# Four graph layers on one core: the issue orders of the first and last period rewritten for every engine

**Profiler page.** How to read it: one execution, slowest core, us unless ns; L and a number is a source line. 1 busy time by engine, 2 the same in 40 slices (tenths; PEclk the granted TensorE clock), 3 DMA queues, 4 the chain that set the end, 5 groups by cost and what they waited for, 6 DMA issues and landing times.

```text
span 2307.3 us, 43017 instructions
## 1 busy us (share of the span) xinstructions
PE 2236.8 (97%) x14084; PEld 2001.9 (87%) x14084; DVE 1708.2 (74%) x3673; ACT 1358.1 (59%) x3122; POOL 1055.6 (46%) x1369
## 2 busy tenths in 40 slices
...
GB/s 169 180 71 100 47 95 83 71 92 59 98 61 79 83 71 93 58 99 67 74 92 61 92 60 97 78 68 91 58 100 61 84 82 73 92 59 95 24 15 19
...
## 3 DMA queue, kind: packets, MB, share of 16 engines
...
## 4 chain that ended last, share of the span: by engine, by line
PE 87%; DVE 4%; issue 2%; DMA 2%; POOL 2%; SPq 1%; ACT 1%; ACTq 0%; DVEq 0%; POOLq 0%
PE ps L1103 28%; PE ps L1104 27%; PE ps L1105 27%; PE ps L1215 1%; DVE y L1004 1%; PE ps L1274 1%; PE ps L1266 1%; SPq L554 1%; POOL sq_sum L691 1%; DVE h_lo L1010 1%; PE ps L1171 1%; DVE blocks L957 1%; DMA v_b<-in_L_gnn_b 1%; DVE sq_sum L1074 0%; PE ps L1160 0%
## 5 line engine op out<-in xcount | busy, mean ns | idle before, releaser
L1103 PE MATMUL ps<-adj_hi,h_hi 128*128 128x512 f32 x1536 | 619.1, 403 | 32.3 <-DVE h_lo L1010 30.7
L1105 PE MATMUL ps<-adj_hi,h_lo 128*128 128x512 f32 x1536 | 607.1, 395 | 0.0
L1104 PE MATMUL ps<-adj_lo,h_hi 128*128 128x512 f32 x1536 | 607.0, 395 | 0.0
L691 POOL TENSOR_TENSOR sq_sum<-sq_sum,sq 128x256 f32<-128x256 f32 x384 | 323.6, 843 | 255.5 <-ACT sq L824 239.7
L1103 PEld LDWEIGHTS ps<-adj_hi,h_hi 128*128 128x128 f32 x1536 | 289.8, 189 | 85.7 <-DVE h_lo L1010 36.3
L1105 PEld LDWEIGHTS ps<-adj_hi,h_lo 128*128 128x128 f32 x1536 | 289.0, 188 | 70.4
L1104 PEld LDWEIGHTS ps<-adj_lo,h_hi 128*128 128x128 f32 x1536 | 289.8, 189 | 47.0
L824 ACT ACTIVATE sq<-ps,b_col 128x256 f32<-128x256 f32 x512 | 214.3, 471 | 154.6 <-PE ps L1105 57.3
L1103 PE MATMUL ps<-ac_hi,w_hi 128*128 128x256 f32 x1024 | 289.8, 283 | 4.8 <-DVE ac_lo L1063 4.2
L1103 PE MATMUL ps<-w_hi,act_hi 128*128 128x256 f32 x1024 | 291.3, 285 | 1.6 <-DVE tail L1094 1.6
L1105 PE MATMUL ps<-w_hi,act_lo 128*128 128x256 f32 x1024 | 288.9, 282 | 0.0
...
## 6 DMA issues: line engine op xcount, KB each, us to landing
plain<-in_adj SPq DMA_DIRECT2D x256, 256.0 KB, 2.7
blocks<-in_adj SPq DMA_DIRECT2D x1024, 64.0 KB, 2.3
...
```

The costliest lines, as they stand in the source:

```text
L691: nc.gpsimd.tensor_tensor(sq_sum[:, :], sq_sum[:, :], sq[:, q, :], ALU.add).then_inc(sum_ok, 1)
L1103: nc.tensor.matmul(o, w_hi, m_hi, start=start, stop=False, skip_group_check=skip)
L1104: nc.tensor.matmul(o, w_hi, m_lo, start=False, stop=False, skip_group_check=skip)
L1105: return nc.tensor.matmul(o, w_lo, m_hi, start=False, stop=stop, skip_group_check=skip)
```

**Starting point.**

| what | value |
|---|---|
| median of three runs | 2306.59 us |
| the profiled execution's own time | 2309.39 us |
| its span in the profile | 2307.3 us |
| PE busy | 2236.8 us (97%) |
| DVE, ACT, POOL busy | 1708.2, 1358.1, 1055.6 us |
| PE busy in 0 to 20, 20 to 40, 40 to 60, 60 to 80, 80 to 100 us | 0.00, 17.00, 20.00, 19.69, 5.58 us |
| PE busy in 100 to 400 us | 285.51 us of 300 |
| PE busy in 400 to 2000 us | 1588.82 us of 1600 |
| PE busy in 2000 to 2280 and 2280 to 2308 us | 278.03 of 280, 22.21 of 28 us |
| granted clock of PE in 80 to 100 us, over the core | 0.58, 0.995 |

**Task.**

```python
# layer 0: five groups of the first 25 nodes, two normalised graph convolutions each
h = relu(layernorm(x))
fused = 0
for g, idx in enumerate(GROUPS):
    A = adj[idx, idx] + eye;  norm_adj = dinv * A * dinv
    s = relu(norm_adj @ (h[idx] @ W1[g]) + b1[g])
    o = relu(norm_adj @ (s @ W2[g]) + b2[g])
    fused[idx] += softmax(fusion_w)[g] * o
x = x + fused
# layer 1
h = relu(layernorm(x));  x = x + adj @ (h @ weight) + bias
# layer 2
h = relu(layernorm(x));  hn = (adj / (rowsum(adj) + EPS)) @ h
x = x + relu(concat(h, hn) @ weight + bias)
# layer 3
h = relu(layernorm(x));  agg = epsilon * h + adj @ h
u = silu(rmsnorm(agg @ W1 + b1) * rms_weight);  x = x + u @ W2 + b2
```

**Modification.** Only the text of the tables FIRST and LAST differs. Each engine has the same set of steps before and after, and the steps, their waits and the steady table ORDER are as before. What moves within the first 100 us, and an excerpt of the end:

```diff
         FIRST = {
             "sp": """
-                plain.0@0 vx.0@0 vident@0 vx.1@0 plain.1@0 vmask.0@0 vmask.1@0 stage.0@0 ld.0@0 ld.1@0 vw.0@0 plain.2@0 vw.1@0
-                ld.2@0 stage.1@0 plain.3@0 ld.3@0 ld.4@0 plain.4@0 vw.2@0 ld.5@0 plain.5@0 vstore.0@0 vw.3@0 stage.2@0 vw.4@0
-                vacc@0 plain.6@0 ld.6@0 load_x.0@0 ld.7@0 plain.7@0 stage.3@0 ld.8@0 plain.8@0 load_first@0 vstore.1@0 ld.9@0
-                plain.9@0 load_x.1@0 ld.10@0 ld.11@0 plain.10@0 ld.12@0 plain.11@0 ld.13@0 plain.12@0 ld.14@0 ld.15@0
+                plain.0@0 vx.0@0 vx.1@0 vmask.1@0 plain.1@0 vmask.0@0 vident@0 stage.0@0 ld.0@0 vw.0@0 plain.2@0 vw.1@0 ld.1@0
+                ld.2@0 ld.3@0 plain.3@0 load_x.0@0 stage.1@0 plain.4@0 vw.2@0 ld.4@0 plain.5@0 vstore.0@0 vw.3@0 vacc@0
+                stage.2@0 vw.4@0 ld.5@0 ld.6@0 plain.6@0 stage.3@0 ld.7@0 ld.8@0 plain.7@0 load_first@0 load_x.1@0 vstore.1@0
+                plain.8@0 ld.9@0 ld.10@0 plain.9@0 ld.11@0 plain.10@0 ld.12@0 plain.11@0 ld.13@0 ld.14@0 plain.12@0 ld.15@0
...
             "pool": """
-                vrs.0@0 vrs.1@0 vpow.0@0 vvectors@0 vb2@0 vpow.1@0 vectors@0 rstd.1.0@0 rstd.1.1@0 prepare@0 xb.0@0 xb.1@0
+                vrs.0@0 vrs.1@0 vpow.0@0 vvectors@0 vb2@0 vpow.1@0 vectors@0 rstd.1.0@0 prepare@0 xb.0@0 xb.1@0 xb.2@0
...
             "dve": """
-                vstat.0@0 vstat.1@0 vdeg.0@0 vh.0@0 vnorm.0@0 turn.0@0 vdeg.1@0 vh.1@0 vnorm.1@0 turn.1@0 vmax@0 vfuse@0
-                adj_lo.0@0 vs2.0.0@0 vs2.0.1@0 vs2.0.2@0 turn.2@0 adj_lo.1@0 vs2.0.3@0 vres.0.0@0 turn.3@0 vres.0.1@0
...
-                vres.3.0@0 vres.3.1@0 vs2.4.0@0 turn.6@0 adj_lo.5@0 vs2.4.1@0 vres.4.0@0 vres.4.1@0 turn.7@0 adj_lo.6@0
-                turn.8@0 bn.1.0@0 bn.1.2@0 aggr.1.0@0 aggr.1.2@0 w_lo.3@0 norm.1.0@0 adj_lo.7@0 h_lo.1.0@0 turn.9@0 norm.1.1@0
+                vstat.0@0 vstat.1@0 vdeg.0@0 vh.0@0 vnorm.0@0 vdeg.1@0 turn.0@0 vh.1@0 vnorm.1@0 vmax@0 turn.1@0 vs2.0.0@0
+                vs2.0.1@0 vs2.0.2@0 vfuse@0 adj_lo.0@0 turn.2@0 vs2.0.3@0 vres.0.0@0 vres.0.1@0 vres.0.2@0 adj_lo.1@0
...
+                turn.6@0 vres.3.1@0 adj_lo.5@0 vs2.4.0@0 adj_lo.6@0 vs2.4.1@0 vres.4.0@0 vres.4.1@0 w_lo.3@0 turn.7@0 bn.1.0@0
+                bn.1.2@0 aggr.1.0@0 aggr.1.2@0 bn.1.4@0 turn.8@0 norm.1.0@0 norm.1.1@0 h_lo.1.0@0 adj_lo.7@0 bn.1.6@0
...
             "pe": """
-                agg2.1.0@0 agg1.1.0.0@0 agg2.1.1@0 agg1.1.0.1@0 agg2.1.2@0 agg2.1.3@0 agg2.1.4@0 agg2.1.5@0 agg2.1.6@0
+                agg2.1.0@0 agg2.1.1@0 agg1.1.0.0@0 agg1.1.0.1@0 agg2.1.2@0 agg2.1.3@0 agg2.1.4@0 agg2.1.5@0 agg2.1.6@0
...
         LAST = {
             "sp": """
-                store.3@2 store.0@1 store.1@1 store.2@1 store.3@1
+                store.3@2 store.2@1 store.0@1 store.1@1 store.3@1
             """,
...
             "pe": """
-                down.2.1@1 bcast.3@1 down.2.2@1 down.2.3@1 down.3.0@1 down.3.1@1 down.3.2@1 down.3.3@1
+                bcast.3@1 down.2.3@1 down.3.0@1 down.3.1@1 down.3.2@1 down.3.3@1
             """,
```

More of the change, by code:

```diff
@@ L308, in gnn_stack @@
[L308 to L311, removed]
@@ new lines, in gnn_stack @@
+                plain.8@0 ld.9@0 ld.10@0 plain.9@0 ld.11@0 plain.10@0 ld.12@0 plain.11@0 ld.13@0 ld.14@0 plain.12@0 ld.15@0
+                plain.13@0 ld.0@1 plain.14@0 plain.15@0 plain.0@1 plain.1@1 ld.1@1 plain.2@1 plain.3@1 ld.2@1 plain.4@1
+                plain.5@1 plain.6@1 ld.3@1 plain.7@1 plain.8@1 plain.9@1 load_x.0@1 load_first@1 plain.10@1 ld.4@1 ld.5@1
+                ld.6@1 load_x.1@1 ld.7@1 ld.8@1 plain.11@1 ld.9@1 ld.10@1 plain.12@1 ld.11@1 ld.12@1 ld.13@1 plain.13@1
+                ld.14@1 ld.15@1 plain.14@1 plain.15@1 plain.0@2 plain.1@2 ld.0@2 ld.1@2 ld.2@2 plain.2@2 plain.3@2 plain.4@2
@@ L314, in gnn_stack @@
+                store.0@0 plain.5@2 plain.6@2 store.1@0 plain.7@2 plain.8@2 ld.3@2 load_first@2 load_x.0@2 plain.9@2 ld.4@2
+                ld.5@2 ld.6@2 plain.10@2 ld.7@2 ld.8@2 ld.9@2 ld.10@2 store.2@0
             """,
             "pool": """
-                vrs.0@0 vrs.1@0 vpow.0@0 vvectors@0 vb2@0 vpow.1@0 vectors@0 rstd.1.0@0 rstd.1.1@0 prepare@0 xb.0@0 xb.1@0
-                xb.2@0 xb.3@0 rstd.2.0@0 hs.0@0 xb.4@0 xb.5@0 xb.6@0 xb.7@0 rstd.2.1@0 hs.1@0 hs.2@0 hs.3@0 fsum.0@0
-                rstd.3.0@0 fsum.1@0 fsum.2@0 tail.0@0 tail.1@0 fsum.3@0 fsum.4@0 tail.2@0 rstd.3.1@0 tail.3@0 fsum.5@0
@@ L319, in gnn_stack @@
[L319 to L323, removed]
@@ L324, in gnn_stack @@
-                rstd.1.0@2 tail.5@1 sum.0.2@1 sum.0.3@1 rms.0@1 tail.6@1 xb.0@2 tail.7@1 xb.1@2 rstd.1.1@2 sum.1.0@1 sum.1.1@1
-                sum.1.2@1
+                vrs.0@0 vrs.1@0 vpow.0@0 vvectors@0 vb2@0 vpow.1@0 vectors@0 rstd.1.0@0 prepare@0 xb.0@0 xb.1@0 xb.2@0
+                rstd.1.1@0 xb.3@0 xb.4@0 xb.5@0 xb.6@0 rstd.2.0@0 xb.7@0 hs.0@0 rstd.2.1@0 hs.1@0 hs.2@0 hs.3@0 rstd.3.0@0
+                fsum.0@0 fsum.1@0 tail.0@0 fsum.2@0 tail.1@0 tail.2@0 tail.3@0 fsum.3@0 fsum.4@0 rstd.3.1@0 fsum.5@0 fsum.6@0
@@ new lines, in gnn_stack @@
+                tail.4@0 tail.5@0 fsum.7@0 rstd.1.0@1 tail.6@0 tail.7@0 sum.0.0@0 xb.0@1 sum.0.1@0 sum.0.2@0 sum.0.3@0 rms.0@0
+                rstd.1.1@1 sum.1.0@0 sum.1.1@0 xb.1@1 xb.2@1 sum.1.2@0 xb.3@1 xb.4@1 xb.5@1 xb.6@1 sum.1.3@0 xb.7@1 rms.1@0
+                rstd.2.0@1 sum.2.0@0 hs.0@1 hs.1@1 rstd.2.1@1 hs.2@1 sum.2.1@0 sum.2.2@0 sum.2.3@0 rms.2@0 hs.3@1 rstd.3.0@1
+                fsum.0@1 tail.0@1 sum.3.0@0 sum.3.1@0 fsum.1@1 fsum.2@1 tail.1@1 fsum.3@1 sum.3.2@0 tail.2@1 sum.3.3@0
+                fsum.4@1 rstd.3.1@1 rms.3@0 fsum.5@1 tail.3@1 fsum.6@1 sum.0.0@1 fsum.7@1 sum.0.1@1 rstd.1.0@2 sum.0.2@1
@@ L326, in gnn_stack @@
+                sum.0.3@1 tail.4@1 rms.0@1 tail.5@1 tail.6@1 tail.7@1 sum.1.0@1 sum.1.1@1 rstd.1.1@2 xb.0@2 sum.1.2@1 xb.1@2
             """,
             "act": """
-                rowsum.0@0 rowsum.1@0 vant.0.0.0@0 vant.0.0.1@0 vant.0.0.2@0 vant.0.0.3@0 vyt.0.0@0 vyt.0.1@0 vhid.0.0@0
-                vexp@0 vhid.0.1@0 vant.1.0.0@0 adj_hi.0@0 vant.1.0.1@0 rowsum.2@0 vhid.0.2@0 vhid.0.3@0 adj_hi.1@0 vyt.1.0@0
-                vyt.1.1@0 rowsum.3@0 vhid.1.0@0 w_hi.0@0 adj_hi.2@0 vant.1.1.0@0 vhid.1.1@0 vant.1.1.1@0 vhid.1.2@0 rowsum.4@0
@@ L356, in gnn_stack @@
-                adj_hi.1@2 hid.3.3@0 h_hi.3.4@1 h_hi.3.5@1 adj_hi.2@2 fix_hi.5@1 h_hi.3.6@1 h_hi.3.7@1 silu.3.0@0 adj_hi.3@2
-                act_hi.3.0@0 silu.3.1@0 rowsum.9@2 pt_hi.3.0.0@1
+                rowsum.0@0 rowsum.1@0 vant.0.0.0@0 vant.0.0.1@0 vant.0.0.2@0 vant.0.0.3@0 vyt.0.0@0 vyt.0.1@0 vant.1.0.0@0
+                vhid.0.0@0 vhid.0.1@0 vant.1.0.1@0 vhid.0.2@0 adj_hi.0@0 vexp@0 vhid.0.3@0 vyt.1.0@0 rowsum.2@0 vyt.1.1@0
+                rowsum.3@0 vhid.1.0@0 vant.1.1.0@0 adj_hi.1@0 vhid.1.1@0 vant.1.1.1@0 vhid.1.2@0 adj_hi.2@0 rowsum.4@0
@@ new lines, in gnn_stack @@
+                vhid.1.3@0 vyt.2.0@0 w_hi.0@0 vyt.2.1@0 vhid.2.0@0 w_hi.1@0 vhid.2.1@0 adj_hi.3@0 vant.1.2.0@0 vhid.2.2@0
+                vant.1.2.1@0 vhid.2.3@0 rowsum.5@0 vyt.3.0@0 vyt.3.1@0 vhid.3.0@0 vhid.3.1@0 vant.1.3.0@0 vant.1.3.1@0
+                vhid.3.2@0 vhid.3.3@0 vyt.4.0@0 w_hi.2@0 adj_hi.4@0 vyt.4.1@0 vhid.4.0@0 vhid.4.1@0 adj_hi.5@0 vhid.4.2@0
+                vhid.4.3@0 adj_hi.6@0 rowsum.6@0 w_hi.3@0 rowsum.7@0 adj_hi.7@0 h_hi.1.0@0 h_hi.1.1@0 rowsum.8@0 adj_hi.8@0
+                h_hi.1.2@0 adj_hi.9@0 rowsum.9@0 h_hi.1.3@0 adj_hi.10@0 h_hi.1.4@0 h_hi.1.5@0 rowsum.10@0 h_hi.1.6@0
@@ new lines, in gnn_stack @@
+                h_hi.1.7@0 adj_hi.11@0 adj_hi.12@0 rowsum.11@0 adj_hi.13@0 pt_hi.1.0.0@0 pt_hi.1.0.1@0 rowsum.12@0 adj_hi.14@0
+                adj_hi.15@0 rowsum.13@0 rowsum.14@0 pt_hi.1.1.0@0 h_hi.2.0@0 pt_hi.1.1.1@0 h_hi.2.1@0 rowsum.15@0 h_hi.2.2@0
+                rowsum.0@1 h_hi.2.3@0 h_hi.2.4@0 h_hi.2.5@0 rowsum.1@1 h_hi.2.6@0 h_hi.2.7@0 rowsum.2@1 ht_hi.0.0@0
+                ht_hi.0.1@0 pt_hi.2.0.0@0 pt_hi.2.0.1@0 rowsum.3@1 rowsum.4@1 rowsum.5@1 pt_hi.2.1.0@0 rowsum.6@1 h_hi.3.0@0
+                fix_hi.0@0 ht_hi.1.0@0 ht_hi.1.1@0 pt_hi.2.1.1@0 rowsum.7@1 fix_hi.1@0 h_hi.3.1@0 h_hi.3.2@0 h_hi.3.3@0
@@ new lines, in gnn_stack @@
+                fix_hi.2@0 fix_hi.3@0 rowsum.8@1 adj_hi.0@1 fix_hi.4@0 adj_hi.1@1 rowsum.9@1 h_hi.3.4@0 h_hi.3.5@0 h_hi.3.6@0
+                fix_hi.5@0 h_hi.3.7@0 adj_hi.2@1 rowsum.10@1 fix_hi.6@0 pt_hi.3.0.0@0 pt_hi.3.0.1@0 adj_hi.3@1 adj_hi.4@1
+                sq.0.0@0 hid.0.0@0 sq.0.1@0 fix_hi.7@0 adj_hi.5@1 hid.0.1@0 sq.0.2@0 hid.0.2@0 adj_hi.6@1 sq.0.3@0 adj_hi.7@1
+                hid.0.3@0 h_hi.1.0@1 h_hi.1.1@1 h_hi.1.2@1 pt_hi.3.1.0@0 sq.1.0@0 rowsum.11@1 adj_hi.8@1 silu.0.0@0
+                act_hi.0.0@0 adj_hi.9@1 silu.0.1@0 pt_hi.3.1.1@0 rowsum.12@1 adj_hi.10@1 act_hi.0.1@0 h_hi.1.3@1 adj_hi.11@1
@@ new lines, in gnn_stack @@
+                silu.0.2@0 sq.1.1@0 hid.1.0@0 adj_hi.12@1 h_hi.1.4@1 hid.1.1@0 act_hi.0.2@0 silu.0.3@0 h_hi.1.5@1 act_hi.0.3@0
```

(81 more changed lines are left out.)

111 lines of the change are left out of this document (36 added, 75 removed).

**Estimate beforehand.** PE was taken as the bound, busy 1588.82 of 1600 us mid-span, leaving only losses outside it; 2 + 2 + 1 + 0.5, about 5.5 us, took 2306.6 to 2301.0 us, between 2293 and 2309 in 8 of 10 cases.

**After the run.** The kernel now needs 0.67% less time.

| | before | after |
|---|---|---|
| median | 2306.9 us (four runs, 2305.82 to 2310.06) | 2292.06 us (four runs, 2290.95 to 2293.23) |
| the profiled execution's own time | 2309.39 us | 2293.23 us |
| its span | 2307.3 us | 2291.1 us |
| PE busy in 100 to 400 us | 285.51 us | 294.16 us |
| PE busy in 400 to 2000 us | 1588.82 us | 1588.82 us |

The ratio is 0.9933, with a 95% interval of 0.9916 to 0.9951. The 2292.06 us lie outside the stated range, whose lower end was 2293 us.

The account below looks back on a forecast made before the run.

Parts of the forecast that it names:

- the middle stretch: Behind the gap before layer 1: the rewritten VectorE order may take another 1 us from PE's 3.9 us wait for ac_lo.
- The bias load: Layer 0 bias broadcast, on the chain up to 32.28 us: meets less traffic, 2 us off, 4 us at most.
- The larger mask ahead of the smaller: Start: delays PE's first operand 2 us; later adjacency starves first aggregation 3 us; about 2312 us; slower by over 0.2%: 0.17.
- The gap in front of layer 1: Between layer 0 and the first aggregation: SP issues the load of layer 0's result 2.7 us late; 2 us should go.
- The end: Last 28 us, where PE is idle for 5.8 us: gives perhaps 0.5 us.
- The middle of the span: PE busy 1588.82 of 1600 us, its order kept: tables can only shift the start of that stretch or shorten the end.

**Why the prediction was wrong: the middle stretch was sized at 1 us and gave 10.**

Main cause. The kernel became 14.8 us faster, and the reordering of the steps between 95 and 345 us alone, with the start and the end left as they were, gave 10.35 us of it (2306.93 to 2296.58 us). The largest piece of that which was found is two POOL steps: the copies of the third and fourth tile of x of graph 0 (`tail.2@0`, `tail.3@0`) ahead of a POOL step that waits for VectorE. They let SP load x of graph 1 at 161.2 in place of 170.6 us, so VectorE no longer stood 3.96 us at the statistics of graph 1, and PE's wait for `ac_lo` behind it went from 3.90 to 0.38 us, with 3.4 us at half clock behind that wait. With only these two steps moved the kernel took 2303.46 us, 3.5 us less; with only these two put back in the changed kernel it took 2299.23 us, 7.2 us more.

- **The middle stretch.** The prediction took "another microsecond out of the 3.9 us wait for ac_lo" and nothing else between 95 and 400 us. This is the step that failed. The cause of that wait was not followed back: the chain of waits of before, between 164 and 179 us, runs from POOL's `rstd` through the tail copy and SP to the load. The wait itself gave 3.5 us and the clock behind it 1.7 us. And the sum put every other wait of the stretch at nothing, although PE was idle for 14.5 us of 100 to 400 us; after the change it was idle for 5.8 us. By the two traces the waits for POOL's sums of squares (1.9 us), for ScalarE's results of layer 3 (1.5) and for a low part of layer 1 or 2 (`pt_lo`, 1.4) are gone, those for adjacency parts went from 1.7 to 0.2 and those for `h_lo` from 4.1 to 3.0 us, and a new one of 2.5 us came; with `ac_lo` that is 8.4 us, and 10.1 with the clock. One of the small waits was tried: with one h tile's steps of ScalarE and VectorE taken ahead of two adjacency pieces, on top of the two tail steps, a wait of 1.53 us was gone in the trace and the time 1.3 us lower, which is not clear of noise. The steps behind the remainder of the 10.35 us were not tried one by one; that cause stays open.
- **The bias load.** The prediction took off 2 us because a load of the layer 0 bias was on the chain up to 32.28 us and would meet less traffic. The load did become shorter. From issue to landing it took, before and after, in us at the end of the line:

```profile
v_b<-in_L_gnn_b POOLq DMA_DIRECT2D x1, 640.0 KB, 11.7
v_b<-in_L_gnn_b POOLq DMA_DIRECT2D x1, 640.0 KB, 8.9
```

  In four traces with the old order it took 10.1 to 11.7 us, in four with the new 8.8 to 9.7 us. The reason given was read wrongly in part: SP had issued the second adjacency piece by 18.5 us, before the load's own issue at 20.57 us, and not while it was under way. But nothing was won for PE. From its first matmul to its 250th it took 55.2 to 55.6 us in three and 56.7 us in one of the executions with the old order, 55.3 and 55.3 us in two and 56.2 and 56.6 us in two with the new. The wait of 4.71 us for the load was one of ScalarE. The timeline of PE before shows that PE was busy all through it:

```profile
27.71 5.05 PE L1160 MATMUL ps<-v_yt,v_w 128*128 128x400 f32 x8 [0.69 <-ACT v_yt L723]
32.60 0.27 PE L1137 MATMUL ps<-ident,v_ag 120*120 120x120 f32 x1
33.02 1.58 PE L1160 MATMUL ps<-v_yt,v_w 128*128 128x400 f32 x4
```

  Two products that did not need the ReLU's result filled PE until 32.6 us, and the third began at 33.02 us. No more than half a microsecond could be had there.
- **The larger mask ahead of the smaller.** This was the way to the other side, put at 2 us. A later start is there, but small: with the new order of the start PE began 0.47 to 1.18 us later than before in four profiled executions, with the old one -0.20 to +0.47 us in three. In the changed kernel the small load that the first operand waited for was issued 0.1 us later (8.84 for 8.73 us) and its data were used 1.2 us later (16.50 for 15.30 us). The masks were not swapped back alone, so that they are the cause is not shown. The adjacency pieces did not starve PE: behind the gap and up to 400 us it waited 0.2 us for them in the changed kernel.
- **The gap in front of layer 1.** The prediction took 2 us of the 2.7 us by which SP's queue was late in issuing the load of layer 0's result. That part was right in kind. The changed kernel won 4.1 us in the gap in the trace; the four executions with the old order of the start differ among themselves by 2.3 us shortly behind the gap, and against their mean the three with the whole new FIRST are 2.6 us ahead there. From the end of layer 0 to the first statistics of layer 1 it took 3.0 us (83.55 to 86.53 us) in place of 6.0 us (82.46 to 88.50 us), as SP issued the load at once, at 83.58 us. From there to the first `h_lo` it took 5.0 us (to 91.52 us) in place of 6.0 us (to 94.55 us). The second part was not foreseen. VectorE's `w_lo.3` stood between the two, and POOL's small step ran under it. Before, VectorE and then POOL:

```profile
90.11 2.26 DVE L951 TENSOR_TENSOR w_lo<-stage,w_hi 128x2048 fp32r<-128x2048 f32 x1
...
90.28 2.17 POOL L639 TENSOR_SCALAR ve<-mv 128x4 f32<-128x4 f32 x1 [59.47 <-DVE mv L992]
```

  After, where `w_lo.3` runs at 83.6 us, while the load of x is under way:

```profile
88.31 0.23 POOL L638 TENSOR_SCALAR ve<-mv 128x4 f32<-128x4 f32 x1 [56.94 <-DVE mv L991]
```

  In timed runs the start, bias, masks and gap together, was forecast at 4 us. On top of the new middle it gave 2.7 us (2296.58 to 2293.92 us), and by itself nothing (2306.99 us), as what PE had won at the first product of layer 1 was lost in waits right behind it.
- **The end.** Half a microsecond was foreseen; with the old end the changed kernel took 2293.92 us, so the end gave 1.9 us, and 1.7 us by the traces. Which of its steps gave it was not tried.
- **The middle of the span.** That the steady order passes a lead on unchanged was right: PE's lead was 14.60 us at 375 us and 14.51 us at 1983 us.

The sum of 5.5 us (which gives 2301.1 us, put down as 2301.0) was too small by 9.3 us, and the middle stretch alone was sized 9.35 us too small; that the two agree so well is chance, as the start gave 1.3 us less and the end 1.4 us more than forecast.
